# Attention scores on the two row halves of the array, in pairs of banks, with all loops written out

### What is the reference?

```python
x = L0_attn_x                                  # (4, 512, 256) float32
xn = _layernorm(x, axis=-1)
# attention: 16 heads of 16, no bias
q, k, v = (proj(Wq), proj(Wk), proj(Wv))       # x @ W.T, split in heads
q = q * cos + _rotate_half(q) * sin
k = k * cos + _rotate_half(k) * sin
att = jnp.einsum('bhqd,bhkd->bhqk', q, k) / math.sqrt(hd)
att = jax.nn.softmax(att + mask, axis=-1)      # causal mask
out = jnp.einsum('bhqk,bhkd->bhqd', att, v)
out = out.transpose(0, 2, 1, 3).reshape(B, T, D) @ Wo.T
# feed-forward: operands rounded to 8-bit floats
outputs = _qdot(gelu(_qdot(x, w_gating[0])) * _qdot(x, w_gating[1]), w_linear)
return x + out + outputs
```

### What was edited?

Stacks hold 48 rows of parts (query high, low, high against key high, high, low; the product of the two low parts is dropped) and 2 rows of maxima, 50 in all, and two heads of a step lie above each other in rows 0 to 49 and 64 to 113 of the array. A matmul of scores then uses 64 of the 128 rows. A step's eleven units become six pairs, each of which fills two neighbouring banks, one from each half; s1 and s2 matmuls are issued alternately from opposite halves; one reduction reads both banks. The causal mask is added by two matmuls of 64 rows (128 and 64 columns a head) in place of one of 128 rows. Two pairs of banks serve s1, the turned maxima, the turned attention and the output projection in one fixed order; three banks serve s2. Each batch stores three parts of queries (before: two) and three of keys, and a step loads 4 x 192 KB (before: 4 x 256 KB and a small copy). All hardware loops are written out, and the extra marker increments are gone.

```diff
...
-UNITS = [(3, h, 1) for h in range(4)] + [(2, h, 1) for h in range(4)] + [(1, 0, 2), (1, 2, 2), (0, 0, 4)]
-NU = len(UNITS)
-TILE_UNITS = ((3, 4), (2, 8), (1, 10), (0, 11))
+HALF = 64
+ROWS = 3 * HD
+MROWS = ROWS + 2
+PAIRS = [(3, 0, 1), (3, 1, 1), (2, 0, 1), (2, 1, 1), (1, 0, 2), (0, 0, 2)]
+NP = len(PAIRS)
+NX = 2 * NP
+STEPS = B * G
+TILE_EXPS = ((3, 4), (2, 8), (1, 10), (0, 12))
 EARLY = 2 * (TT - 1)
-TAIL_UNITS = (range(3, 5), range(5, 7), range(7, 8), range(8, NU))
+LAST_UNITS = ((1,), (2,), (3,), (4, 5))
...
-        q_scr = nc.dram_tensor("q_scr", [B, C, 8, 2, HD, T], F32, kind="Internal").ap()
+        q_scr = nc.dram_tensor("q_scr", [B, C, 8, 3, HD, T], F32, kind="Internal").ap()
...
-        bank = [ps(f"bank{n}", [P, 512])[:] for n in range(3)]
+        pair_x = ps("pair_x", [P, 2, 512])
+        pair_y = ps("pair_y", [P, 2, 512])
         pair_g = ps("pair_g", [P, 2, 512])
         pair_u = ps("pair_u", [P, 2, 512])
-        bank += [pair_g[:, 0, :], pair_g[:, 1, :], pair_u[:, 0, :], pair_u[:, 1, :]]
-        bank.append(ps("bank7", [P, 512])[:])
-        DOWN_BANK = (0, 1, 7, 2)
-        LAST_DOWN_BANK = (3, 4, 5, 6)
-        W_BANK = (0, 1, 2, 7)
+        pair = (pair_x, pair_y)
+        bank = [p[:, o, :] for p in (pair_x, pair_y, pair_g, pair_u) for o in range(2)]
+        S2_BANK = (4, 5, 7)
+        PV_BANK = 6
+        DOWN_BANK = (0, 1, 3, 2)
+        LAST_DOWN_BANK = (4, 5, 6, 7)
+        W_BANK = (0, 1, 2, 3)
...
+        pair_order = [("s1", 0, u) for u in range(EARLY // 2, NP)] + [("s1", 1, 0)]
+        for k in range(TT):
+            if k == 1:
+                pair_order.append(("max", 0, 0))
+            pair_order += [("s1", 1, u) for u in LAST_UNITS[k]]
+        for n in range(-1, STEPS):
+            for u in range(NP):
+                if n + 3 < STEPS:
+                    pair_order.append(("s1", n + 3, u))
+                if u == 0 and n > 0 and n % G == 0:
+                    pair_order.append(("turn", n // G - 1, 1))
+                if u in (1, 2) and n > 0 and n % G == 0:
+                    pair_order.append(("y", n // G - 1, u - 1))
+                if u == 2 and n + 2 < STEPS:
+                    pair_order.append(("max", n + 2, 0))
+                if u == 3 and n >= 0 and n % G == G - 1:
+                    pair_order.append(("turn", n // G, 0))
+        pair_order += [("y", B - 1, 0), ("turn", B - 1, 1)]
+        place = {key: at for at, key in enumerate(pair_order)}
+        def buffer(*key):
+            return place[key] % 2
+        def earlier(*key):
+            return place[key] // 2
+        def filled(*key):
+            return place[key] + 1
...
             def store_parts(i):
 
                 sp.wait_ge(s_hi, TT * i + TT)
-                hold(sp)
                 sp.wait_ge(s_lo, TT * i + TT + 1)
-                hold(sp)
-                b = bass.ds(i, 1)
                 for c in range(C):
-                    for n in range(2):
-                        sp.dma_start(q_scr[b, c, :, n], hl[:, n, c, :].bitcast(F32)).then_inc(s_scr, 16)
-                    for n in range(3):
-                        sp.dma_start(k_scr[b, c, :, n], hl[:, n % 2, C + c, :].bitcast(F32)).then_inc(s_scr, 16)
-                sp.wait_ge(s_scr, 160 * i + 320)
-                hold(sp)
+                    for slot, part in ((0, 0), (1, 1), (2, 0)):
+                        sp.dma_start(q_scr[i, c, :, slot], hl[:, part, c, :].bitcast(F32)).then_inc(s_scr, 16)
+                    for slot, part in ((0, 0), (1, 0), (2, 1)):
+                        sp.dma_start(k_scr[i, c, :, slot], hl[:, part, C + c, :].bitcast(F32)).then_inc(s_scr, 16)
+                sp.wait_ge(s_scr, 192 * i + 384)
 
             def load_stacks(i, g):
 
-                hold(sp)
                 c, h0 = g // 2, HG * (g % 2)
-                b = bass.ds(i, 1)
-                src_q = q_scr[b, c, h0:h0 + HG].rearrange("b h a d t -> (b a d) h t")
-                src_k = k_scr[b, c, h0:h0 + HG].rearrange("b h a d t -> (b a d) h t")
-                for n in range(2):
-                    sp.dma_start(q_st[g][32 * n:32 * n + 32].bitcast(F32), src_q).then_inc(s_stk[g], 16)
-                    sp.dma_start(k_st[g][32 * n:32 * n + 32].bitcast(F32),
-                                 src_k[HD * n:HD * n + 32]).then_inc(s_stk[g], 16)
-                sp.dma_start(q_st[g][MROW:MROW + 2].bitcast(F32),
-                             q_st[g][MROW + 2:MROW + 4].bitcast(F32)).then_inc(s_stk[g], 16)
-            def store_max(n, g):
-                sp.wait_ge(s_mte, n + 1)
-                hold(sp)
+                for o in range(2):
+                    heads = slice(h0 + 2 * o, h0 + 2 * o + 2)
+                    part = slice(HALF * o, HALF * o + ROWS)
+                    sp.dma_start(q_st[g][part].bitcast(F32),
+                                 q_scr[i, c, heads].rearrange("h a d t -> (a d) h t")).then_inc(s_stk[g], 16)
+                    sp.dma_start(k_st[g][part].bitcast(F32),
+                                 k_scr[i, c, heads].rearrange("h a d t -> (a d) h t")).then_inc(s_stk[g], 16)
+            def store_max(n):
+                g = n % G
+                sp.wait_ge(s_free[buffer("max", n, 0)], earlier("max", n, 0) + 1)
                 for a in range(2):
-                    row = q_st[g][MROW + a:MROW + a + 1].bitcast(F32).rearrange("r h (t q) -> r (h t) q", t=TT)
-                    sp.dma_start(row, m_t[16 * a:16 * a + 16, :].bitcast(F32)).then_inc(s_ml[g], 16)
+                    for o in range(2):
+                        r = HALF * o + ROWS + a
+                        row = q_st[g][r:r + 1].bitcast(F32).rearrange("r h (t q) -> r (h t) q", t=TT)
+                        m = 16 * a + 8 * o
+                        sp.dma_start(row, m_t[m:m + 8, :].bitcast(F32)).then_inc(s_ml[g], 16)
...
+            def reduce_max(n, u):
+                tile, p, nh = PAIRS[u]
+                w, b = width(tile), buffer("s1", n, u)
+                dve.wait_ge(s_pair, filled("s1", n, u))
+                heads = m_neg[n % 2][:].rearrange("p (o h) t -> p o h t", o=2)[:, :, p:p + nh, tile]
+                scores = pair[b][:, :, 0:nh * w].rearrange("p o (h k) -> p o h k", h=nh)
+                dve.tensor_reduce(heads, scores, AX.X, ALU.max, negate=True).then_inc(s_free[b], 1)
...
+            def mask(diag, o):
+                rows = slice(HALF * o, HALF * o + HALF)
+                n = diag.shape[1]
+                pe.matmul(diag, pick_b[rows, HALF:3 * HALF], mask_b[rows, 0:P].unsqueeze(1).broadcast_to([HALF, n, P]),
+                          start=False, stop=False, skip_group_check=True)
+                return pe.matmul(diag[:, :, HALF:P], pick_b[rows, 0:P],
+                                 mask_b[rows, 0:HALF].unsqueeze(1).broadcast_to([HALF, n, HALF]),
+                                 start=False, stop=True, skip_group_check=True)
+            def s1_room(n, u):
+                if earlier("s1", n, u):
+                    pe.wait_ge(s_free[buffer("s1", n, u)], earlier("s1", n, u))
+            def s1_half(n, u, o, hh):
+                tile, p, _ = PAIRS[u]
+                w, g, part = width(tile), n % G, slice(HALF * o, HALF * o + ROWS)
+                pe.matmul(pair[buffer("s1", n, u)][:, o, hh * w:(hh + 1) * w],
+                          q_st[g][part, p + hh, tile * P:(tile + 1) * P], k_st[g][part, p + hh, 0:w],
+                          start=(hh == 0), stop=False, skip_group_check=True)
+            def s1_masks(n, u):
+                tile, _, nh = PAIRS[u]
+                w = width(tile)
+                for o in range(2):
+                    diag = pair[buffer("s1", n, u)][:, o, 0:nh * w].rearrange("p (h k) -> p h k", h=nh)[:, :, w - P:w]
+                    last = mask(diag, o)
+                last.then_inc(s_pair, 1)
+            def s1(n, u):
+                s1_room(n, u)
+                for hh in range(PAIRS[u][2]):
+                    for o in range(2):
+                        s1_half(n, u, o, hh)
+                s1_masks(n, u)
...
+            def s2_room(n, u, o):
+                v = NX * n + 2 * u + o
+                if v >= 3:
+                    pe.wait_ge(s_exp, v - 2)
+            def s2_half(n, u, o, hh):
+                tile, p, nh = PAIRS[u]
+                w, j, g, v = width(tile), TT - 1 - tile, n % G, NX * n + 2 * u + o
+                part = slice(HALF * o, HALF * o + MROWS)
+                done = pe.matmul(bank[S2_BANK[v % 3]][:, hh * w:(hh + 1) * w],
+                                 k_st[g][part, p + hh, j * P:(j + 1) * P], q_st[g][part, p + hh, j * P:T],
+                                 start=True, stop=True)
+                if hh == nh - 1:
+                    done.then_inc(s_s2, 1)
+            def scores(n, u):
+                more, s2s = n + 3 < STEPS, n + 1 < STEPS
+                if more:
+                    s1_room(n + 3, u)
+                for o in range(2):
+                    if s2s:
+                        s2_room(n + 1, u, o)
```

(254 more changed lines are left out.)

286 lines of the change are left out of this document (104 added, 182 removed).

### What does the profiler show before the change?

One profiled execution on the slowest core, in us unless ns is written; L12 is line 12 of the kernel. 1 busy time (PEld: TensorE's weight loads), 2 busy tenths in 40 slices (PEclk: granted clock), 3 DMA queues, 4 the chain that ended last, 5 costly groups with the idle time before them and its releaser, 6 DMA issues.

```text
span 373.6 us, 6594 instructions
## 1 busy us (share of the span) xinstructions
PE 291.5 (78%) x1960; PEld 195.7 (52%) x1968; DVE 253.4 (68%) x462; ACT 185.0 (50%) x332; POOL 129.7 (35%) x148
## 2 busy tenths in 40 slices
PE   1348578928693797474839999999999999999993
PEld 1234445715471565253626666765668656686462
DVE  2998798727874873578818787766778667787112
ACT  3679184137603930350116665635565545655760
POOL 7557572245324523158003333212233123221420
PEclk9987696968996989695969999999999999999999
DMA  6930690520056995101513444456442755401001
GB/s 244 325 112 0 139 196 9 174 104 0 7 193 171 209 196 203 40 0 40 197 48 79 105 106 96 86 141 129 103 98 48 170 118 115 108 9 60 2 2 56
DMA packets 23296, 39.59 MB, mean 106 GB/s; under 512 B 2256, under 2 KB 9040, under 8 KB 22864
## 3 DMA queue, kind: packets, MB, share of 16 engines
q1 hardware_dynamic: 23280, 39.40, 40.5%
HBM read 23.13 MB, written 12.58 MB: 96 GB/s over the span
## 4 chain that ended last, share of the span: by engine, by line
PE 42%; issue 18%; DVE 15%; SPq 7%; DMA 7%; POOL 5%; ACT 3%; DVEq 0%; POOLq 0%; ACTq 0%
PE bank L871 10%; PE pair_u L998 10%; PE pair_g L986 7%; DMA k_scr<-hl 3%; DMA q_st<-m_t 3%; SPq L257 3%; DVE prod L689 3%; PE bank L865 3%; PE pair_u L986 2%; SPq L255 2%; PE bank L1021 2%; POOL act L385 2%; PE bank L848 2%; DVE w_raw_gu L620 1%; PE pair_u L1006 1%
## 5 line engine op out<-in xcount | busy, mean ns | idle before, releaser
L669 DVE TENSOR_REDUCE m_neg<-bank 128x1 f32<-128x512 f32 (+3 forms) x176 | 105.3, 637 | 41.2 <-PE bank L865 41.1
L551 ACT ACTIVATE probs<-pair_g 128x512 f32<-128x512 f32 (+1 forms) x128 | 66.9, 562 | 63.9 <-PE pair_g L986 63.8
L871 PE MATMUL bank<-k_st,q_st 128*128 128x512 f32 (+3 forms) x256 | 80.0, 381 | 13.7 <-DVE m_neg L669 8.1
L409 POOL TENSOR_SCALAR_AFFINE_SELECT probs<-probs 128x512 f32<-128x512 f32 x64 | 40.1, 637 | 139.1 <-ACT probs L551 139.1
L871 PEld LDWEIGHTS bank<-k_st,q_st 128*128 128x128 f32 x256 | 44.4, 199 | 37.1 <-DVE m_neg L669 26.0
L986 PE MATMUL pair_g<-q_st,k_st 128*128 128x512 f32 (+2 forms) x192 | 49.0, 335 | 9.1 <-DMA q_st<-m_t 8.7
L371 POOL TENSOR_TENSOR qk<-rot 128x512 f32<-128x512 f32 x16 | 23.8, 1486 | 61.5 <-DVE rot L654 61.5
L998 PE MATMUL pair_u<-probs,v_st 128*32 128x128 f32 (+3 forms) x512 | 44.0, 441 | 0.0
L986 PEld LDWEIGHTS pair_g<-q_st,k_st 128*128 128x128 f32 x192 | 30.9, 191 | 13.9 <-issue 7.9
L865 PE MATMUL bank<-mask_b,ident_b 128*128 128x128 bf16 (+2 forms) x176 | 35.9, 258 | 0.0
L551 ACT ACTIVATE probs<-pair_u 128x512 f32<-128x512 f32 (+1 forms) x48 | 27.4, 571 | 12.2 <-PE pair_u L986 12.2
(11 more groups left out here) (113 smaller groups left out, 534.1 us busy)
## 6 DMA issues: line engine op xcount, KB each, us to landing
q_st<-q_scr SPq DMA_DIRECT2D x32, 256.0 KB
k_st<-k_scr SPq DMA_DIRECT2D x32, 256.0 KB
k_scr<-hl SPq DMA_DIRECT2D x24, 256.0 KB
q_scr<-hl SPq DMA_DIRECT2D x16, 256.0 KB
res<-L_attn_x SPq DMA_DIRECT2D x4, 512.0 KB, 3.5
out<-res SPq DMA_DIRECT2D x4, 512.0 KB, 3.1
q_st<-q_st SPq DMA_DIRECT2D x3, 512.0 KB, 8.7
k_st<-k_st SPq DMA_DIRECT2D x3, 512.0 KB, 9.2
```

The lines of the kernel that those rows point to most:

```text
L409: pool.affine_select(diag, diag, [[0, HG], [1, P]], ALU.is_ge, 0.0, base=0, channel_multiplier=-1).then_inc(s_sel, 1)
L551: act.activation(probs[(g + 1) % 2][tile][:, h:h + nh, :], bank[3 + u % 3][:, 0:nh * w].rearrange("p (h q) -> p h q", h=nh), ACT.Exp, scal ...
L669: dve.tensor_reduce(m_neg[g % 2][:, h:h + nh, tile], bank[s1_bank(n, u)][:, 0:nh * w].rearrange("p (h k) -> p h k", h=nh), AX.X, ALU.max, ...
L871: last = pe.matmul(b[:, hh * w:(hh + 1) * w], q_st[g][:, h + hh, tile * P:(tile + 1) * P], k_st[g][:, h + hh, 0:w], start=(hh == 0 and not ...
```

### How long did it take before?

| measure | value |
|---|---|
| median of 3 runs | 378.06 us (376.31 to 378.41) |
| span of the profiled execution | 373.6 us |
| busy: PE, PEld, DVE, ACT, POOL | 291.5, 195.7, 253.4, 185.0, 129.7 us |
| mean granted TensorE clock | 0.913 |
| PE busy from 201 to 345 us | 141.5 of 144 us |
| chain that ended last, by engine | PE 42%, issue 18%, DVE 15%, DMA 7%, SP's queue 7% |

### Faster or slower?

The kernel now needs 5.0% more time.

The changed kernel takes 397.02 us (391.84 to 401.75, 4 runs) against 377.27 us: a ratio of 1.050 (1.045 to 1.056). The forecast was 363 us. The profiled execution spans 395.5 us for 373.6 us.

What follows compares the result with a forecast made beforehand. It took TensorE (PE) as the limit in attention, busy for 9.93 of 9.93 us a step. 378 - 22 (attention) + 6.6 (stores) gave about 363 us, 8 times in 10 between 349 and 383 us; chance of faster 0.75.

Steps and rivals of the forecast that it cites:

- 22 us off for attention: Attention steps: thirteen with both score products save 20 us, the last three, without s1, about 2 us.
- 6.6 us for the stores: Stores of parts, twelve blocks per batch for ten: 3.3 us more for the last batch, the same for the first.
- the smaller stack loads make up for it: Batches between first and last: smaller stack loads offset the additional stores, so nothing was charged there.
- The saving on PE: Attention step: score matmuls side by side save up to 2.25 us, masks add 0.45 us; 1.5 us saved, step 8.4 us.
- the strongest way to the other side: Attention: PE's waits for reductions on two bank pairs, plus masks, stretch steps to 10.3 us; 391 us; slower overall 0.18.
- the cost of the written-out loops: All hardware loops written out: put at zero.

### Why was the prediction wrong?

The forecast took 22 us off for attention and added 6.6 us for the stores; the changed kernel took 19.8 us more than the one before, about 35 us from that. In the profiled executions the span grew by 21.9 us: 13.9 us ahead of attention's first product, 7.5 us from there to the last value products (175.4 us for 167.9), 0.5 us after them. So the kernel became slower mostly through what lies ahead of attention, the stores; the forecast missed mostly in attention, where 22 us saved became 7.5 us lost.

**Main cause of the longer time: the stores.** The change stores the query's high part twice, twelve blocks of 256 KB per batch for ten. That alone, put into the kernel before, took it from 377.5 to 389.3 us (ratio 1.033, 1.027 to 1.039): 11.7 of the 19.8 us. The forecast charged it for the first and the last batch, 6.6 us, and held that in between the smaller stack loads make up for it. That step failed, by 5 us. Every batch's parts overwrite the buffer that the stores of the batch before read, so each store holds up the next batch; with the third query block alone, in the kernel before, the stores began 0, 2.8, 6.1 and 9.2 us later, and attention 12.1 us later. The stack loads are not in that chain: the delay was there in a kernel whose loads were unchanged. In the changed kernel attention started 13.9 us late, and with two query parts stored only 1.6 us late. The whole then fell only from 397.0 to 390.8 us, since attention itself stayed slow.

**The saving on PE was sized well, but the step does not follow PE alone.** The forecast put a plain step at 8.4 us from 9.93. PE is busy for 8.2 us of it, and opposite halves do run at once. The step took 9.23 us: in it PE stood 0.8 us at the first product, waiting for the maxima. They are turned after the third of six pairs, 4.0 us after a step's first value product, where it was 2.2 us before (after the third of eleven units), then copied by ACT and sent by four DMAs where there were two. With the maxima turned after the first pair, that wait was gone and another took its place: about 0.7 us for the reduction of the bank pair, and the step was 9.08 us. That the step would follow PE's work alone is the step of the forecast that failed here. So the strongest way to the other side that the forecast named, waits on two pairs of banks, is real, but bounds a plain step only once the maxima come earlier, and leaves the step at 9.08 us and not at the 10.3 us that it was given.

**At full clock the gain would have been about 8 us, not 22.** From the first step's value products to the last's, 15 intervals, the kernel before took 159.3 us. Those of the changed kernel that ran at full clock were 9.24 us for a plain step, 23.4 us for the two around an output projection and 8.2 us for those without s1, which were 7.2 to 7.7 before; seven, three and two of these make 151.3 us, an estimate of what attention takes at full clock.

**The clock was not in the forecast at all.** These 15 intervals took 165.0 us, 13.7 us more than that sum; the steps that were long had a granted clock of 0.50 to 0.92, and in them eight value matmuls took 1.86 us for 1.00. Before, PE was busy for 164.5 of 167.9 us of attention and its clock was 0.99; now it is busy for 155.6 of 175.4 us, waits in each step, and the clock falls again and again. The stretch of 11.7 us of idle PE ahead of attention does not explain this: filled with matmuls, it left the clock at 0.65 and 0.81 in the windows after it and the time at 396 us. With the maxima turned after the first pair, the same stretch of attention took 165.4 us at 0.92 for 175.4 us at 0.86, and the whole 388.9 us.

That the waits in a step bring the clock down fits this in part. Twice it went from full to 0.50 within half a microsecond of the end of a wait of 0.8 us for the maxima (at 227.3 us after one that ended at 226.9, at 237.5 us in one that ended at 237.7). But after the same wait, ended at 287.1 us, it stayed full, and the kernel with earlier maxima also waits about 0.7 us in each step. Nor do waits explain that it stays low: from 238.0 to 253.9 us PE was busy without a break and the granted clock was 0.50, where the kernel before, just as unbroken, ran at 0.99. That the matmuls now use 48 or 50 rows and not 128 is a rival that no run tests alone; with two query parts stored and the maxima turned earlier the same matmuls ran at 0.95. The cause of the low clock stays open.

**Right was** the cost of the written-out loops, put at zero, as far as the start of attention shows it: with two query parts stored and all loops written out attention started 1.6 us late, and 1.4 us of that are the additional DMA issues for the maxima (2.07 us from the first issue to the start of the last transfer, 0.65 us before).

With both mended, two query parts stored and the maxima turned after the first pair, the kernel takes 372.1 us, 1.5% (0.9 to 2.2%) faster than before. That is 24.9 us less than the changed kernel, where the two gave 6.3 and 8.2 us singly; the clock in attention was 0.95 then for 0.86, and why the two together raise it more was not tested.

### What carries over to other kernels?

An additional store costs its full time in every round in which the next round waits for the stored buffer; look for the wait on that buffer (here 29 us of ACT's idle time before) ahead of pricing bytes that are saved elsewhere. When the busiest engine gets faster, price the loop that comes next: follow one value from where it is made to where the next step needs it, through every queue, and place its start as early in the step as the data allow. A PE that is no longer busy throughout may also run at the lower clock (here an estimated 13.7 us of attention), so a forecast from durations at full clock is a bound.

### What did the hardware show?

Matmuls on opposite row halves do not keep to the order of issue: in the order s2, s1, s2, s1 with s1 on the half of the s2 ahead of it, the second s2 started 0.01 us after the first and 0.33 us before the first s1 that had been issued ahead of it. The Trainium skill, page "TensorE: Matmul & The Clock Gate", section "Step-by-step: what each phase is for", says that matmuls stay in program order and only weight loads are pulled ahead; for matmuls on different row halves the trace differs, and the measurement decides.
